# A graph transformer layer on one core: the skip projection moved from the projection stage to the edge stage, gather tables apart, and edges laid out in runs of four

### What does this kernel compute?

```python
xn = _layernorm(x)
# graph attention
ee = edge_attr @ W_edge.T                      # 64 features an edge
m = xn @ W_n2m.T                               # 256 -> 128
q, k, v = m @ Wq.T + bq, m @ Wk.T + bk, m @ Wv.T + bv
e = ee @ We.T
kj = k[src] + e
alpha = einsum('ehc,ehc->eh', q[dst], kj) * scale
alpha = softmax of alpha over the edges of one dst
out = segment_sum((v[src] + e) * alpha, dst)
x_r = m @ Wskip.T + bskip                      # the skip projection
beta = sigmoid(concat([out, x_r, out - x_r]) @ Wbeta.T)
gnn = (beta * x_r + (1 - beta) * out) @ W_m2n.T
# linear attention: q, k = elu(. + b) + 1; out = q (k'v) / (q sum(k)); @ wo + bo
x = x + gnn + mix(xn)
x = x + _layernorm(x) @ weight.T + bias
```

### What does the change do?

Project multiplies by k, v and q weights alone (384 columns instead of 512) and writes two tables, `kv_tab` (1 KB a row) and `q_tab` (512 B a row). Setup multiplies `Wskip` and `W_n2m` into one 256x128 matrix and appends it to `mixk`; attend's key matmul then has 384 columns instead of 256, and VectorE adds the skip bias and SyncE writes `skip_tab`. An edge tile now holds edges 4p to 4p+3 on partition p, so DRAM rows of one partition are contiguous in `edge_attr`, `vj_tab` and `run_tab`; softmax puts the scores back in order with four copies, and aggregate with strided operands. Attend turns two 64-feature edge tiles in one transpose of 128 columns against a zero-padded `edgeT`, for the next unit ahead of time. The selection matmuls of aggregate read 128 rows, 115 of them zero, instead of 13. The other setup changes follow from these.

```diff
 setup
-                K.mixk.fill(nc, dve, mixk[:], split, 2)
+                nc.vector.tensor_copy(K.mixks.high[:, :, 0:D], mixk[:]).then_inc(split, 1)
...
+                for c in range(DC):
+                    mm = nc.tensor.matmul(psD[:, P + c * C:P + (c + 1) * C], n2m_nat[:, c * P:(c + 1) * P], skipT[:],
+                                          start=True, stop=True)
...
 project
-                        sp.dma_start(tiles(K.kvqs_tab, done), pr[done.s][:]).then_inc(tabs_out[done.s], 16)
+                        sp.dma_start(tiles(K.kv_tab, done), kv_of(done)).then_inc(tabs_out[done.s], 16)
+                        sp.dma_start(tiles(K.q_tab, done), q_of(done)).then_inc(tabs_out[done.s], 16)
...
-                        for n in range(T):
-                            dve.wait_ge(p_done, done.j * T + n + 1)
-                            nc.vector.tensor_tensor(pr[done.s][:, n, :], psP[n][:], K.b_kvqs[:],
-                                                    ALU.add).then_inc(p_added, 1)
+                        for n in range(0, T, 2):
+                            dve.wait_ge(p_done, done.j * T + n + 2)
+                            for to, lo, hi in ((kv_of(done), 0, 2 * C), (q_of(done), 2 * C, 3 * C)):
+                                nc.vector.tensor_tensor(
+                                    to[:, n:n + 2, :], psP[:, n:n + 2, lo:hi],
+                                    K.b_kvqs[:, lo:hi].rearrange("p (a d) -> p a d", a=1).to_broadcast([P, 2, hi - lo]),
+                                    ALU.add).then_inc(p_added, 1)
...
-                                pe.wait_ge(p_added, (late.j - 1) * T + n + 1)
-                            split_matmul(nc, psP[n][:], mT[late.s], K.kvqsT,
+                                pe.wait_ge(p_added, (late.j - 1) * T + n // 2 * 2 + 2)
+                            split_matmul(nc, psP[:, n, 0:3 * C], mT[late.s], K.kvqT,
...
 attend
-            return unit_rows(dram, st).rearrange("(t p) d -> p t d", p=P)
+            return unit_rows(dram, st).rearrange("(p t) d -> p t d", t=T)
...
+                        mid.wait(sp, skip_added, 2)
...
+                        sp.dma_start(unit_rows(K.skip_tab, mid).rearrange("(p t) d -> p t d", t=T), skip[mid.s][:]
+                                     ).then_inc(skip_out[mid.s], 16)
...
-                            out=kv[st.slot(6)][:, n, :], out_offset=None, in_=K.kvqs_tab.rearrange("n (a c) -> (n a) c", a=2),
+                            out=kv[st.slot(6)][:, n, :], out_offset=None, in_=K.kv_tab[:, :],
...
-                            out=qd[st.slot(6)][:, n, :], out_offset=None, in_=K.kvqs_tab.rearrange("n (a c) -> (n a) c", a=4),
+                            out=qd[st.slot(6)][:, n, :], out_offset=None, in_=K.q_tab[:, :],
...
                     dve.wait_ge(k_done, st.j * 2 + g + 1)
+                    if g == 0:
+                        st.wait_dma_free(dve, skip_out)
                     nc.vector.tensor_tensor(
-                        z1[st.s][:, 2 * g:2 * g + 2, :], psK[:],
+                        skip[st.s][:, 2 * g:2 * g + 2, :], psK[:, :, D:D + C],
+                        K.b_kvqs[:, 3 * C:4 * C].rearrange("p (a d) -> p a d", a=1).to_broadcast([P, 2, C]),
+                        ALU.add).then_inc(skip_added, 1)
+                    nc.vector.tensor_tensor(
+                        z1[st.s][:, 2 * g:2 * g + 2, :], psK[:, :, 0:D],
...
+                    for n in range(2):
+                        mm = nc.tensor.transpose(
+                            psX[:, n, :], ea[st.slot(3)][:, 2 * n:2 * n + 2, :].rearrange("p t r -> p (t r)"),
+                            K.ident[:])
+                    mm.then_inc(eaT_done, 1)
...
-                        for n in range(T):
-                            mm = nc.tensor.matmul(psE[:, n, :], eaT[mid.s][:, n * P:(n + 1) * P], K.edgeT[:],
+                        for n in range(2):
+                            mm = nc.tensor.matmul(psE[:, 2 * n:2 * n + 2, :], eaT[mid.s][:, n, :], K.edgeT[:],
...
                                 pe.wait_ge(z_done, mid.j * 2 + g)
+                                pe.wait_ge(skip_added, mid.j * 2 + g)
...
-                                    mm = split_matmul(nc, psK[:, n, :], xnT[mid.s], K.mixk, rows, (slice(None), c),
+                                    mm = split_matmul(nc, psK[:, n, 0:D + C], xnT[mid.s], K.mixks, rows, (slice(None), c),
...
+                        if g == 0 and st.ahead(1).valid():
+                            turn_edges(st.ahead(1))
...
-                        nc.tensor.transpose(psS[0:H * T, :], sc[score.s][:].rearrange("p h t -> p (h t)"),
+                        nc.tensor.transpose(psS, sc[score.s][:].rearrange("p h t -> p (h t)"),
...
 softmax
+                for h in range(0, H, 2):
+                    nc.vector.tensor_copy(score[:, h, :].rearrange("u (p t) -> u t p", t=T),
+                                          raw[:, h, :].rearrange("u (t p) -> u t p", t=T)).then_inc(score_set, 1)
...
 aggregate
-        wg = [t.sb(f"ag_wg{s}", [WR, U], BF16) for s in range(4)]
+        wg = [t.sb(f"ag_wg{s}", [P, U], BF16) for s in range(4)]
...
-                    sp.dma_start(vj[st.slot(4)][:], unit_rows(K.vj_tab, st).rearrange("(t p) d -> p t d", p=P)
+                    sp.dma_start(vj[st.slot(4)][:], unit_rows(K.vj_tab, st).rearrange("(p t) d -> p t d", t=T)
...
-                    sp.dma_start(wg[st.slot(4)][:], frm).then_inc(wg_in[st.slot(4)], 16)
+                    sp.dma_start(wg[st.slot(4)][0:WR, :], frm).then_inc(wg_in[st.slot(4)], 16)
...
-                        sp.dma_start(unit_rows(K.run_tab, done).rearrange("(t p) d -> p t d", p=P),
+                        sp.dma_start(unit_rows(K.run_tab, done).rearrange("(p t) d -> p t d", t=T),
...
-                            mm = nc.tensor.transpose(psR[late.s][:, n, :], run[late.slot(4)][:, n * P:(n + 1) * P], K.ident[:])
+                            mm = nc.tensor.transpose(psR[late.s][:, n, :], run[late.slot(4)][:].rearrange("c (p t) -> c t p", t=T)[:, n, :],
+                                                     K.ident[:])
...
-                        nc.scalar.copy(vT[st.s][:], psV[st.s][:]).then_inc(v_copied, 1)
+                        nc.scalar.copy(vT[st.s][:].rearrange("c (p t) -> c t p", t=T),
+                                       psV[st.s][:].rearrange("c (t p) -> c t p", t=T)).then_inc(v_copied, 1)
...
+                for s in range(4):
+                    nc.gpsimd.memset(wg[s][:], 0.0).then_inc(wg_zero, 1)
...
 combine
-                    sp.dma_start(ax[slot][:, :, 1, :], half_rows(K.kvqs_tab, st)[:, :, 3 * C:4 * C]).then_inc(skip_in[slot], 16)
+                    sp.dma_start(ax[slot][:, :, 1, :], half_rows(K.skip_tab, st)).then_inc(skip_in[slot], 16)
...
-        self.sel_w = t.sb("sel_w", [WR, C], BF16)
-        self.sel_m = t.sb("sel_m", [WR, C], BF16)
+        self.sel_w = t.sb("sel_w", [P, C], BF16)
+        self.sel_m = t.sb("sel_m", [P, C], BF16)
```

More of the change, by code:

```diff
@@ L237, in setup @@
         we_nat = t.sb("we_nat", [P, R])
-        wedge_nat = t.sb("wedge_nat", [R, R])
+        wedge_nat = t.sb("wedge_nat", [R, 2, R])
         m2n_nat = t.sb("m2n_nat", [P, DC, P])
@@ L244, in setup @@
         weT = t.sb("weT", [R, C])
+        skipT = t.sb("skipT_nat", [P, C])
         mixq, mixk = t.sb("mixq_nat", [P, DC, D]), t.sb("mixk_nat", [P, DC, D])
@@ L264, in setup @@
         zero_row = t.sb("zero_row", [1, C])
-        sel_w = t.sb("sel_w_f", [WR, C])
-        sel_m = t.sb("sel_m_f", [WR, C])
+        sel_w = t.sb("sel_w_f", [P, C])
+        sel_m = t.sb("sel_m_f", [P, C])
         psA = t.psum("setup_psA", [P, 512])
@@ L285, in setup @@
             (we_nat[:], A["L0_gnn_We"]),
-            (wedge_nat[:], A["L0_gnn_W_edge"]),
+            (wedge_nat[:, 0, :], A["L0_gnn_W_edge"]),
+            (wedge_nat[:, 1, :], A["L0_gnn_W_edge"]),
             (m2n_nat[:], A["L0_gnn_W_m2n"].rearrange("(c p) m -> p c m", c=DC)),
@@ L331, in _ @@
             def _(pool):
+                nc.gpsimd.memset(K.edgeT[:], 0.0).then_inc(edge_zero, 1)
                 nc.gpsimd.memset(prev_i[:], -1).then_inc(edges_filled, 1)
@@ L397, in _ @@
                 dve.wait_ge(cols_turned, 3)
[L398 to L402, removed]
+                for cols, ps in ((K.src_cols[:], psE), (K.dst_cols[:], psF), (K.pos_cols[:, :, 0:T], psG)):
+                    nc.vector.tensor_copy(cols.rearrange("p u t -> p t u"),
+                                          ps[:, 0:T * NU].rearrange("p (t u) -> p t u", t=T))
                 dve.wait_ge(weights_in, 16 * len(loads))
@@ L431, in _ @@
                 K.mixq.fill(nc, dve, mixq[:], split, 0)
-                K.mixk.fill(nc, dve, mixk[:], split, 2)
+                nc.vector.tensor_copy(K.mixks.high[:, :, 0:D], mixk[:]).then_inc(split, 1)
+                dve.wait_ge(split, 3)
+                nc.vector.tensor_tensor(K.mixks.low[:, :, 0:D], mixk[:], K.mixks.high[:, :, 0:D], ALU.subtract
+                                        ).then_inc(split, 1)
```

(113 more changed lines are left out.)

14 lines of the change are left out of this document (8 added, 6 removed).

### What does the profiler show before the change?

One profiled execution on the slowest core, in us unless ns is written; L12 is line 12 of the kernel. 1 busy time (PEld: TensorE's weight loads), 2 busy tenths in 40 slices (PEclk: granted clock), 3 DMA queues, 4 the chain that ended last, 5 costly groups with the idle time before them and its releaser, 6 DMA issues. The chain is left out here.

```text
span 3592.3 us, 82923 instructions
## 1 busy us (share of the span) xinstructions
PE 3206.1 (89%) x20933; PEld 2763.9 (77%) x20933; DVE 2955.3 (82%) x7872; ACT 1915.6 (53%) x4224; POOL 2371.9 (66%) x2680
## 2 busy tenths in 40 slices
PE   3877788979999999998539988999999999999999
PEld 2554555667888788877415558999999999999998
DVE  4756677877777787777677768999999999999998
ACT  2544455623333333333114437777777777777776
POOL 3655667757777777777313327777777777777775
PEclk8989999989999999999755558999999999999999
DMA  3999999965555555555129973333333333333332
GB/s 121 226 186 192 213 233 254 271 207 168 168 165 169 168 168 167 167 169 170 57 65 186 188 177 102 109 111 107 112 105 114 106 113 106 112 108 110 109 108 77
DMA packets 440151, 535.65 MB, mean 149 GB/s; under 512 B 119684, under 2 KB 326812, under 8 KB 427360
## 3 DMA queue, kind: packets, MB, share of 16 engines
q1 hardware_dynamic: 383652, 432.00, 45.3%
q0 software_dynamic: 56448, 103.06, 11.4%
HBM read 326.83 MB, written 208.03 MB: 149 GB/s over the span
## 5 line engine op out<-in xcount | busy, mean ns | idle before, releaser
L1354 POOL DMA_INDIRECT cb_ax<-run_tab,cb_last_edge x392 | 385.5, 984 | 129.2 <-issue 106.6
L749 POOL DMA_INDIRECT at_kv<-kvqs_tab,at_idx x392 | 388.0, 990 | 120.1 <-issue 119.1
L755 POOL DMA_INDIRECT at_qd<-kvqs_tab,at_idx x392 | 374.2, 955 | 119.5 <-issue 117.3
L931 ACT ACTIVATE at_ex<-at_z,minus_one 128x512 f32<-128x512 f32 x196 | 141.7, 723 | 564.0 <-DVE at_z L790 564.0
L562 DVE TENSOR_TENSOR pj_pr<-pj_psP,b_kvqs 128x512 f32<-128x512 f32 x392 | 243.0, 682 | 172.7 <-DMA kvqs_tab<-pj_pr 169.6
L900 PE MATMUL at_acc<-at_xn,at_phi 128*128 128x257 f32 x1568 | 378.6, 385 | 0.0
L225 POOL DMA_INDIRECT pos_tab<-pj_pos x294 | 299.9, 1020 | 84.1 <-issue 75.7
L179 PE MATMUL at_psK<-mixk_high,at_xnT_low 128*128 128x256 f32 x784 | 247.3, 315 | 83.2 <-DVE at_z L790 83.0
L639 ACT ACTIVATE pj_xn<-pj_x,pj_mr 128x256 f32<-128x256 f32 x392 | 214.3, 595 | 191.6 <-DVE pj_mr L568 191.0
L900 PEld LDWEIGHTS at_acc<-at_xn,at_phi 128*128 128x128 f32 x1568 | 289.0, 193 | 35.0 <-issue 0.4
L225 POOL DMA_INDIRECT pos_tab<-ag_pos x98 | 95.1, 971 | 296.3 <-DVE ag_pos L1231 291.0
(11 more groups left out here) (264 smaller groups left out, 11691.7 us busy)
## 6 DMA issues: line engine op xcount, KB each, us to landing
kvqs_tab<-pj_pr SPq DMA_DIRECT2D x98, 1024.0 KB
pj_x<-in_x_dram SPq DMA_DIRECT2D x98, 512.0 KB, 9.9
at_x<-in_x_dram SPq DMA_DIRECT2D x98, 512.0 KB, 4.4
cb_x<-in_x_dram SPq DMA_DIRECT2D x196, 256.0 KB, 3.1
out_dram<-cb_y SPq DMA_DIRECT2D x196, 256.0 KB
vj_tab<-at_vj SPq DMA_DIRECT2D x98, 256.0 KB
ag_vj<-vj_tab SPq DMA_DIRECT2D x98, 256.0 KB, 5.5
run_tab<-ag_rows SPq DMA_DIRECT2D x98, 256.0 KB, 5.7
```

The lines of the kernel that those rows point to most:

```text
L749: nc.gpsimd.indirect_dma_start(out=kv[st.slot(6)][:, n, :], out_offset=None, in_=K.kvqs_tab.rearrange("n (a c) -> (n a) c", a=2), in_offse ...
L755: nc.gpsimd.indirect_dma_start(out=qd[st.slot(6)][:, n, :], out_offset=None, in_=K.kvqs_tab.rearrange("n (a c) -> (n a) c", a=4), in_offse ...
L1354: nc.gpsimd.indirect_dma_start(out=ax[st.slot(8)][:, n, 0, :], out_offset=None, in_=K.run_tab[:, :], in_offset=bass.IndirectOffsetOnAxis(a ...
```

### What were the times without the change?

| stretch (us) | stage | TensorE busy | VectorE busy | GpSimd busy | granted clock | DMA share | GB/s |
|---|---|---|---|---|---|---|---|
| 50 to 712 | project | 543.88 | 465.02 | 432.32 | 0.95 | 0.97 | 223 |
| 712 to 1740 | attend | 930.24 | 803.12 | 766.63 | 0.98 | 0.57 | 169 |
| 1865 to 2150 | aggregate | 278.69 | 199.54 | 92.13 | 0.50 | 0.88 | 182 |
| 2150 to 3592 | combine | 1422.24 | 1385.67 | 1068.01 | 0.99 | 0.37 | 107 |

### What was expected?

Project bound by transfers, attend by GpSimd and then TensorE, aggregate by TensorE at half clock; 3589 - 100 + 35 - 55 + 6 = 3475 us with the clock lift, 3530 without; predicted 3490 us, range 3425 to 3565.

### What happened to the run time?

Run time went down by 2.6%.

The changed kernel took 3502.86 us (median of four runs, 3497.06 to 3504.8), the kernel before 3590.51 us beside it: a ratio of 0.9741, 95% interval 0.9704 to 0.9777. The profiled execution has a span of 3495.2 us, 97.1 us shorter than that of before.

What follows compares the result with a forecast made beforehand.

Steps and rivals of the forecast that it cites:

- Project is held by bytes, 100 us off: Project: transfers hold the stage; a unit moves 1,280 KB, 17% less, with matmuls a quarter shorter; 100 us off.
- the cut of 17% in bytes: Project: without the skip quarter a unit moves 1,280 KB instead of 512 KB in and 1,024 KB out.
- Attend goes from GpSimd's limit to TensorE's, 35 us lost: Attend: GpSimd's gathers hold it at 10.2 us a unit; wider matmuls make TensorE the limit at about 10.5, 35 us lost.
- 9.4 us a unit plus 1.3 for the columns less 0.3: Attend: TensorE's busy time, plus 24 matmuls widened by 128 columns, less fewer transposes and loads; taken as about 10.5 us.
- TensorE's part of that sum: Attend: TensorE busy 9.4 us a unit, skip columns add 1.3, fewer transposes and loads give back about 0.3.
- 128-row selection operands may lift the clock, a little better than even: Aggregate: 128-row operands in place of 13-row ones may lift TensorE's clock from 0.50; chance slightly better than even.
- With the lift, VectorE and transfers set about 2.3 us a unit, 55 us off: Aggregate: if the clock rises, VectorE and transfers in 2 KB runs set about 2.3 us a unit; 55 us off.
- Softmax and setup add 6 us: Softmax and setup: their extra copies add about 6 us.
- the sum of 3475 us that held with the lift: Whole kernel, if aggregate's clock rises: 3589 - 100 + 35 - 55 + 6 = 3475 us.
- between 3475 and 3530 us: Whole kernel: 3475 us if aggregate's clock rises, 3530 us if not; the rise given slightly better than even odds.

### Why was the prediction right in sum and wrong in steps?

The forecast was 3490 us with a range of 3425 to 3565 us; the kernel took 3502.86. The main cause of the gain is that project, whose transfers are full, moves 256 KB less a unit: with those bytes alone put back, project took 678.3 us instead of 598.6, against 685.0 before the change, and the kernel's ratio to the kernel before went from 0.9741 to 0.9948. The second is TensorE's clock in aggregate, which went from 0.50 to 0.93 while the stage went from 275.9 to 247.1 us.

- **Project is held by bytes, 100 us off.** Right in mechanism, a seventh too large: 86.4 us. With the bytes of the change and the old 512 matmul columns project took 603.5 us, inside the 598.6 to 608.9 us of five traces with it as changed, so the shorter matmuls bring at most a few us. The stage was read as 662 us long, cut off at 712 us, though its last matmul starts at 736.8 us. The size was off because the cut of 17% in bytes was taken to count over most of the stage: early on a unit went from 8.2 to 6.7 us (22 and 27 units in 180 us), but at the end, where TensorE was full, only from 5.5 to 5.4 us.
- **Attend goes from GpSimd's limit to TensorE's, 35 us lost.** This step failed. Its own terms, 9.4 us a unit plus 1.3 for the columns less 0.3, add up to 10.4 and not to the 10.5 it went on with, 20 us over GpSimd's 10.2 and not 35; and the limit didn't move. GpSimd's gathers with their gaps fill 600.4 of 600 us after the change as well. Attend lost 12.2 us, and 11.7 of them are longer gathers, all those of k and v: 399.7 us for 388.0, a mean of 1020 ns for 990. In the traces of all eight kernels, from 997.5 to 1009.8 us, attend less the sum of its gathers is 235 to 236 us. The long gathers meet one instruction: each of more than 1.1 us, 74 after the change and 48 before, began while VectorE's instruction that writes `at_phi` ran, and ended 0.81 to 0.83 us after one had ended. Leaving out the skip table's write changed nothing (1009.8 us, 77 such gathers); leaving out the skip projection as well gave 48 of them and 1001.5 us. So the added compute, not the added transfer, makes more gathers fall on that instruction; which part of it does stays open, and no run moved the instruction itself.
- **TensorE's part of that sum.** Its busy time grew from 9.35 us a unit to 9.87 (888.96 of 970 us at 10.2 us a unit, and 912.33 of 950 at 10.28), half of the 1.0 us in the sum. The columns cost what was said: the starts of the wide matmuls lie 0.174 us apart instead of 0.118, 1.3 us for 24 (the mean durations of 412 and 286 ns would have made it 1.5). But part of the busy time before was matmuls running out while TensorE waited for VectorE. In one unit of each trace the next wide matmul starts 2.08 us after the group of eight ahead of it before the change, 0.18 us behind that group's end, and 1.54 us after it now, ahead of the end, so the durations couldn't be added to it.
- **128-row selection operands may lift the clock, a little better than even.** They do. With 13 rows again, and all else as changed, the granted clock of aggregate was 0.50 and the stage 276.9 us; with 128 rows it was 0.93 and 247.1 us. TensorE was busy 276.01 of the 276.9 us at half clock, so the busy share on the page doesn't tell whether the clock is granted. At the clock of 0.93 its time in the stage is 160 us.
- **With the lift, VectorE and transfers set about 2.3 us a unit, 55 us off.** Mis-sized: 247.1 us is 2.5 us a unit, 28.8 us off. The sum took the 2 KB runs as a help to the transfers and the strided operands as free. With the old edge order in aggregate and the clock lifted, the stage took 236.3 us, 2.4 us a unit, at a DMA share of 0.99 and 215 GB/s: 512 B pieces were no slower than 2 KB runs at 205 GB/s. The new order costs 10.8 us there (7 to 16 us by five traces with it). What in it costs them isn't shown. ScalarE's copy with its output strided by 16 B took 1080 ns, the contiguous one 586, and VectorE's product waited 21.0 us for it, but waited less for the selection matmul, 18.7 us for 41.8. The transposes waited longer for the load of v + e, 78.8 us in 220 for 70.0 in 236, and their strided weight loads are part of that change too. None of these was tried alone. The Trainium skill (DMA: Bandwidth & Descriptors, Specifications) gives 512 B as the least transfer for line rate. The traces agree as far as they go: 215 GB/s in 512 B pieces, 205 in pieces of 2 KB. The Trainium skill (SBUF — State Buffer, Door 1) says that SBUF is organised in 16-byte lines and that each step to another line costs. The copy's 1080 ns for 586, at one value in each line, agree with it.
- **Softmax and setup add 6 us.** 6.7 us: 2.5 in setup, 4.2 between attend and aggregate.

That the time fell so near the forecast is in part luck, as errors cancel: project 14 us less, aggregate 26 us less, attend 23 us better than in the sum of 3475 us that held with the lift. And odds slightly better than even between 3475 and 3530 us would give about 3500; the forecast of 3490 leaned further to the lift.

### What carries over to other kernels?

Work that a full transfer stage writes out and reads back much later is worth moving to a stage whose engine has slack: here 256 KB a unit less where the DMA engines were full was worth 70 to 80 us, and the same bytes in a stage held by GpSimd cost nothing that could be seen. Work added to a stage can still cost time by shifting what its slowest engine meets: here by where the gathers fall against one instruction of VectorE. Before widening a layout for longer transfer pieces, look whether the pieces in place are slow at all, and what the strided operand costs the engine that has to undo it: here the copy went from 586 to 1080 ns. And read the granted clock beside the busy time: a TensorE that is always busy at 0.50 isn't necessarily one with too much work.

### What did the runs show of the hardware that was not expected?

- Two selection matmuls padded from 13 to 128 rows with zeros moved the granted clock of the stage from 0.50 (1.2 GHz) to 0.93, with the same columns; beside them the stage has only transposes.
- An indirect gather of 128 rows on GpSimd takes about 0.95 us (median 0.946 to 0.949 us in eight traces for k and v), unless it begins while VectorE forms `at_phi` from two operands in SBUF: all 516 gathers of attend that took more than 1.1 us in the eight traces began there and ended 0.81 to 0.83 us after such an instruction; the longest took 2.05 us. Before the change the longest gather of k and v took 1.46 us; without the skip work it took 1.47, but five gathers of q then took over 2 us.
- DMA engines that are full move very different rates in one stage: 188 GB/s early in project and 276 at its end, with the same transfers a unit; why was not tried.
